# Splitting the routed experts of a perceiver kernel for fp32r, with seams by row tiles, one reciprocal for all heads and a stationary router

### What is the reference?

```python
...
    def _L1_xattn_ref(x, latents, Wq, Wkv, Wout, gm, bm, gl, bl):
        import jax, jax.numpy as jnp
        import numpy as np
        D_MODEL = 512
        D_HEAD = 64
        NHEADS = 8
        IN_DIM = D_HEAD * NHEADS
        EPS = 1e-05

        def layernorm(x, g, b):
            mu = jnp.mean(x, axis=-1, keepdims=True)
            var = jnp.var(x, axis=-1, keepdims=True)
            return (x - mu) * jax.lax.rsqrt(var + EPS) * g + b
        scale = D_HEAD ** (-0.5)
        xn = layernorm(x, gm, bm)
        ln = layernorm(latents, gl, bl)
        q = ln @ Wq
        kv_input = jnp.concatenate([xn, ln], axis=-2)
        kv = kv_input @ Wkv
        k, v = jnp.split(kv, 2, axis=-1)

        def heads(t):
            B, S, _ = t.shape
            return t.reshape(B, S, NHEADS, D_HEAD).transpose(0, 2, 1, 3)
        q, k, v = (heads(q), heads(k), heads(v))
        q = q / scale
        sim = jnp.einsum('bhid,bhjd->bhij', q, k)
        sim = sim - jax.lax.stop_gradient(jnp.max(sim, axis=-1, keepdims=True))
        attn = jax.nn.softmax(sim, axis=-1)
        out = jnp.einsum('bhij,bhjd->bhid', attn, v)
        B, H, L, dh = out.shape
        out = out.transpose(0, 2, 1, 3).reshape(B, L, H * dh)
        return out @ Wout
...
    def _L1_ffn_ref(x, router_w, rg, ru, rd, sg, su, sd):
        import jax, jax.numpy as jnp
        import numpy as np
        B, S, H = (4, 1024, 512)
        E, K = (8, 2)
        I_R, I_S = (4 * H, 8 * H)
        CAP_FACTOR = 1.25
        SCALE = 1.0
        b, s, h = x.shape
        T = b * s
        capacity = max(int(CAP_FACTOR * T / E), 1)
        xf = x.reshape(T, h)
        eps = jnp.finfo(x.dtype).eps
        xn = xf * jax.lax.rsqrt(jnp.mean(xf * xf, axis=-1, keepdims=True) + eps)
        logits = xn @ router_w.T
        probs = jax.nn.softmax(logits, axis=-1)
        topk_p, topk_i = jax.lax.top_k(probs, K)
        rw = topk_p / jnp.sum(topk_p, axis=-1, keepdims=True)
        one_hot = jax.nn.one_hot(topk_i, E, dtype=x.dtype)
        mask = one_hot.sum(1)
        wdense = (one_hot * rw[..., None]).sum(1)
        sel = mask.T.astype(bool)
        order = jnp.argsort(~sel, axis=1, stable=True)
        dispatch = order[:, :capacity]
        count = sel.sum(axis=1)
        valid = (jnp.arange(capacity)[None, :] < count[:, None]).astype(x.dtype)
        xg = xf[dispatch]
        gate = jax.nn.silu(jnp.einsum('ech,ehi->eci', xg, rg))
        up = jnp.einsum('ech,ehi->eci', xg, ru)
        eout = jnp.einsum('eci,eih->ech', gate * up, rd)
        w = jnp.take_along_axis(wdense.T, dispatch, axis=1)
        contrib = eout * (w * valid)[..., None]
        routed = jnp.zeros_like(xf).at[dispatch.reshape(-1)].add(contrib.reshape(-1, h))
        shared = jax.nn.silu(x @ sg) * (x @ su) @ sd
        return shared + SCALE * routed.reshape(b, s, h)
    x = x + _L0_xattn_ref(_layernorm(x, axis=-1), ctx_1024, ctx_1024)
    x = x + _L0_attn_ref(_layernorm(x, axis=-1), L0_attn_W_in, L0_attn_w_conv, L0_attn_b_conv, L0_attn_W_x, L0_attn_W_dt, L0_attn_b_dt, L0_attn_A_log, L0_attn_D, L0_attn_W_out)
    x = x + _L0_ffn_ref(_layernorm(x, axis=-1), L0_ffn_w1, L0_ffn_conv_w, L0_ffn_conv_b, L0_ffn_w2)
    x = x + _L1_xattn_ref(ctx_1024, _layernorm(x, axis=-1), L1_xattn_Wq, L1_xattn_Wkv, L1_xattn_Wout, L1_xattn_gm, L1_xattn_bm, L1_xattn_gl, L1_xattn_bl)
    x = x + _L1_attn_ref(_layernorm(x, axis=-1), L1_attn_gamma, L1_attn_w_qkv, L1_attn_temperature, L1_attn_w_out)
    x = x + _L1_ffn_ref(_layernorm(x, axis=-1), L1_ffn_router_w, L1_ffn_rg, L1_ffn_ru, L1_ffn_rd, L1_ffn_sg, L1_ffn_su, L1_ffn_sd)
    return x
```

### What was edited?

1. The routed expert's products become split products too. The gathered rows (`xg_hi`, `xg_lo`, 80 columns) are stationary and the weights move, so the result has the 80 places on the partitions; four transposes turn the activation back before the down product. ScalarE makes the high half of all the routed weights and VectorE the residual, in the place of the raw weights. The order of a step changes: the down product and the transposed activation of a step are used in the next one, the shared expert runs one to two steps ahead, and the expert's rows are returned in the next expert's first step. TensorE's program is written out for all experts instead of a loop. The weights come laid out so that each partition reads one run.
2. Seams go by row tiles: every stage's last product signals each row tile, and sum, statistics, inverse root, scaling and transposes follow tile by tile.
3. In the key projection the first of four maxima of a block is taken ahead of the key's residual.
4. At the end of the fourth stage the eight heads' totals are gathered on eight partitions by a selector, inverted with one reciprocal and spread again by a selector product; the output product goes head pair by head pair; the output weights are split earlier, and the fifth stage's weight loads and their split start earlier.
5. In the router's logits the router is stationary and the rows move; the result is transposed. The shared expert's first products stand between the steps of the routing. The gather of rows is made of two fp32r passes over a split `xn`.

```diff
         s6 = Map(nc, base, 229344)
-        rgu = s6("rgu", [P, 2, 2, DT, EC])
-        rd = s6("rd", [P, 2, EC // P, D])
-        sh_raw = s6("sh_raw", [P, 2, 3, D])
+        over = Map(nc, s6.at, 229344)
+        rgu_raw = over("rgu_raw", [P, 2, 2, DT, EC])
+        rd_raw = over("rd_raw", [P, 2, EC // P, D])
+        sh_raw = over("sh_raw", [P, 2, 3, D])
+        rgu_lo = s6("rgu_lo", [P, 2, 2, DT, EC], F32R)
+        rd_lo_t = s6("rd_lo", [P, 2, EC // P, D], F32R)
+        sh_lo_t = s6("sh_lo", [P, 2, 3, D], F32R)
+        at = s6.at
+        rgu_hi = s6("rgu_hi", [P, 2, 2, DT, EC], F32R)
+        over = Map(nc, at + 16384, s6.at)
+        dispatch = over("dispatch", [P, TT, NE, CAP], F32R)
...
-        weighed = s6("weighed", [P, TT, NE, CAP])
+        xg_hi = s6("xg_hi", [P, DT, NE, CAP], F32R)
+        xg_lo = s6("xg_lo", [P, DT, NE, CAP], F32R)
...
@@ -641,7 +672,8 @@
                     load_turn(q * 2 + (2 + s), 1 - s, key_turns[q, s], row_turns[q, s], scale_turns[q, s])
             load_turn(KCHUNKS - 1, 1, key_dram[last], value_dram[last], sd_dram[:, last])
 
...
+            def load_expert(e, j, i):
+                sp.dma_start(rgu_raw[:, j % 2, i].rearrange("p t n -> p (t n)"), expert_cols[e, j, i]).then_inc(rgu_loaded[i][j % 2].sem, 16)
+
+            def load_rows(e, j):
...
+            def load_turn6(e, j, later, last=False):
+                n = e * 4 + j
+                (e2, j2), (e3, j3) = ((later, k % 4) if k > 3 else (e, k) for k in (j + 2, j + 3))
+                if not last or j < 2:
+                    sp.wait_ge(*r_g(n + 1))
+                    load_expert(e2, j2, 0)
+                if not last or j < 1:
+                    sp.wait_ge(*s_down(n + 2))
+                    load_shared(e3, j3)
+                if not (first_step(e, j) or last and j == 3):
+                    sp.wait_ge(*r_down(n))
+                    load_rows(*((e, j + 1) if j < 3 else (later, 0)))
+                if not last or j < 2:
+                    sp.wait_ge(*r_u(n + 1))
+                    load_expert(e2, j2, 1)
 
             for j in range(4):
-                load_step(0, j)
...
+            with sp.Fori(1, NE - 1) as e:
                 for j in range(4):
-                    load_step(e, j)
-
-            sp.wait_ge(*s6_x(TT))
-            sp.dma_start(out.rearrange("o (t p) d -> p (o t) d", p=P), x_res[:]).then_inc(stored, 16)
...
+            def ln_scale(r, tt):
+
+                pool.wait_ge(ln_stats, r * TT + tt + 1)
+                link(pool, nc.gpsimd.tensor_scalar(ln_ve[:, tt:tt + 1], ln_mv[:, tt, 1:2], LN_EPS, None, ALU.add))
+                nc.gpsimd.tensor_tensor(ln_rstd[:, tt:tt + 1], ln_ve[:, tt:tt + 1], neg_half[:, tt:tt + 1], ALU.pow).then_inc(ln_scaled, 1)
...
+            def expert_hi(e, j, i):
+
+                act_e.wait_ge(*rgu_loaded[i][j % 2]((e * 2 + (j // 2 + 1)) * 16))
+                nc.scalar.activation(rgu_hi[:, j % 2, i], rgu_raw[:, j % 2, i], ACT.Copy).then_inc(rgu_high.sem, 1)
...
+            def expert_act(e, later, last=False):
                 for j in range(4):
                     n = e * 4 + j
-                    for half in range(2):
-                        act_e.wait_ge(*r_mm(n * 2 + (half + 1)))
-                        nc.scalar.activation(r_gate[:, half], ps[:, 0, 0:2 * CAP], ACT.Silu).then_inc(r_silu.sem, 1)
-                        if half == 0:
-                            if not (last and j == 3):
-                                shared_hi(e, j + 1) if j < 3 else shared_hi(e + 1, 0)
-                            act_e.wait_ge(*s_g(n + 1))
-                            nc.scalar.activation(s_gate[:], ps[:, 1], ACT.Silu).then_inc(s_silu.sem, 1)
-                    act_e.wait_ge(*s_mul(n + 1))
-                    nc.scalar.activation(s_act_hi[:], s_act[:], ACT.Copy).then_inc(s_ahi.sem, 1)
-                act_e.wait_ge(*r_down(e * 4 + 4))
-                nc.scalar.activation(expert_out[0:CAP, e], ps[0:CAP, 3], ACT.Copy).then_inc(eo_done.sem, 1)
-
-            expert_act(0, True, False)
+                    act_e.wait_ge(*r_g(n + 1))
+                    act_e.sem_inc(act_passed, 1)
+                    nc.scalar.activation(r_gate[0:CAP], ps[0:CAP, 0], ACT.Silu).then_inc(r_silu.sem, 1)
+                    following = (e, j + 1) if j < 3 else (later, 0)
+                    if not (last and j == 3):
+                        expert_hi(*following, 0)
+                        expert_hi(*following, 1)
+                    if j == 0 and not first_step(e, j):
+                        output_out(e - 1)
+                    if not (last and j >= 2):
+                        shared_gate(n + 2)
+                    if not (last and j >= 1):
+                        shared_hi(*((e, j + 3) if j < 1 else (later, j - 1)))
+                    if not (last and j >= 2):
+                        shared_act_hi(n + 2)
+                    act_e.wait_ge(*r_T(n + 1))
+                    nc.scalar.activation(r_act_hi[:], ps[:, 1, 0:4 * CAP].rearrange("p (k c) -> p k c", c=CAP), ACT.Copy).then_inc(r_ahi.sem, 1)
+                    if not (last and j == 3):
...
+            def ln_measure(tt, rows):
+
+                link(dve, nc.vector.bn_stats(ln_st[:, tt], rows[:, tt]))
+                nc.vector.bn_aggr(ln_mv[:, tt], ln_st[:, tt]).then_inc(ln_stats, 1)
+
+            def ln_row(n, tt, rows):
+
+                dve.wait_ge(ln_scaled, n + 1)
+                nc.vector.tensor_scalar(xn[:, tt], rows[:, tt], ln_mv[:, tt, 0:1], ln_rstd[:, tt:tt + 1],
+                                        ALU.subtract, ALU.mult).then_inc(xn_ready, 1)
+
+            def ln_rows(r, take):
 
                 for tt in range(TT):
-                    link(dve, nc.vector.bn_stats(ln_st[:, tt], rows[:, tt]))
-                    nc.vector.bn_aggr(ln_mv[:, tt], ln_st[:, tt]).then_inc(ln_stats, 1)
-                dve.wait_ge(ln_scaled, r + 1)
-                for tt in range(TT):
-                    nc.vector.tensor_scalar(xn[:, tt], rows[:, tt], ln_mv[:, tt, 0:1], ln_rstd[:, tt:tt + 1],
-                                            ALU.subtract, ALU.mult).then_inc(xn_ready, 1)
+                    take(tt)
+                    ln_measure(tt, x_res)
+                    if tt:
+                        ln_row(r * TT + tt - 1, tt - 1, x_res)
+                ln_row(r * TT + TT - 1, TT - 1, x_res)
 
...
-            def peaks(c, p, first):
-                for kt in range(KT):
+            def peaks(c, p, first, kts=range(KT)):
+                for kt in kts:
                     n = (c * PAIRS + p) * KT + kt
                     dve.wait_ge(*peak_mm(n + 1))
                     if not (first and p == 0 and kt == 0):
@@ -1566,8 +1701,9 @@
 
             def project_dve(c, s, first=False):
                 for p in range(PAIRS):
+                    peaks(c - 1, p, first, (0,))
                     keys_lo(c, s, p)
...
             with dve.Fori(1, KCHUNKS) as i:
                 add_probs(i, False)
-            weights_lo(3 + DT, wout_lo[:], wout_hi[:], wout_raw[:])
             dve.wait_ge(*s4_pv(KCHUNKS * PAIRS * KT))
             dve.wait_ge(*bv_ready(1))
...
+                dve.wait_ge(*inv_out(p + 1))
+                nc.vector.tensor_tensor(o_raw[:, p], ps[:, 4 + p], inv_rows[:, p], ALU.mult).then_inc(o_norm.sem, 1)
             for p in range(PAIRS):
                 dve.wait_ge(*o_hi(p + 1))
-                nc.vector.tensor_tensor(xT_lo[:, p], o_raw[:, p], xT_hi[:, p].bitcast(F32), ALU.subtract).then_inc(o_lo.sem, 1)
-            dve.wait_ge(*s4_out(1))
-            for tt in range(TT):
-                nc.vector.tensor_tensor(x_res[:, tt], ps[:, tt], x_res[:, tt], ALU.add).then_inc(s4_x.sem, 1)
-
-
-            dve.wait_ge(*s4_x(TT))
-            ln_rows(5)
+                nc.vector.scalar_tensor_tensor(xT_lo[:, p], o_raw[:, p], bv[:, p:p + 1], xT_hi[:, p].bitcast(F32),
+                                               ALU.add, ALU.subtract).then_inc(o_lo.sem, 1)
...
+            def unit_row(tt):
+                dve.wait_ge(*x5_rn(2 * tt + 2))
                 nc.vector.tensor_scalar(xn[:, tt], xn[:, tt], sum_sq[:, tt:tt + 1], None, ALU.mult).then_inc(xn_ready, 1)
-            qkv_lo(0)
+
+            for tt in range(TT + 2):
+                if tt < TT:
+                    dve.wait_ge(*s4_out(tt + 1))
+                    nc.vector.tensor_tensor(x_res[:, tt], ps[:, 4 + tt], x_res[:, tt], ALU.add).then_inc(s4_x.sem, 1)
+                    dve.wait_ge(*s4_x(tt + 1))
+                    ln_measure(tt, x_res)
+                if 1 <= tt <= TT:
+                    ln_row(5 * TT + tt - 1, tt - 1, x_res)
+                if tt >= 2:
+                    unit_row(tt - 2)
...
+            def expert_lo(n, j, i):
+
+                dve.wait_ge(*rgu_high(n * 2 + (i + 1)))
+                nc.vector.tensor_tensor(rgu_lo[:, j % 2, i], rgu_raw[:, j % 2, i], rgu_hi[:, j % 2, i].bitcast(F32),
+                                        ALU.subtract).then_inc(rgu_low.sem, 1)
+
...
```

(257 more changed lines are left out.)

416 lines of the change are left out of this document (244 added, 172 removed).

### What does the profiler show before the change?

The page is one execution under the profiler, slowest core; times in us unless marked ns, Lnnn a source line. Parts: engine busy times, 40 slices in busy tenths (PEclk is TensorE's granted clock), DMA queues, the critical chain, the costliest instruction groups (busy, mean ns, idle before and its releaser), DMA issues.

```text
span 2994.6 us, 36129 instructions
## 1 busy us (share of the span) xinstructions
PE 2654.0 (89%) x12663; PEld 1783.4 (60%) x12666; DVE 1653.9 (55%) x1945; ACT 917.1 (31%) x1233; POOL 522.3 (17%) x333
## 2 busy tenths in 40 slices
PE   6999978666654799999989999999496899999999
PEld 5888857422222566666654444444375777888885
DVE  5566553499977477777776666666534222222221
ACT  2222243433333222222215555555232111111110
POOL 4566530165620311111100000000000000000000
PEclk9999999888876899999989999999797999999999
DMA  6232313300011123334222232221113266666660
GB/s 239 89 122 112 86 57 103 126 7 7 4 56 72 56 113 137 143 126 154 103 94 85 87 125 84 115 96 42 56 56 110 98 208 207 208 208 210 209 207 32
DMA packets 142637, 333.39 MB, mean 111 GB/s; under 512 B 20106, under 2 KB 53078, under 8 KB 122596
## 3 DMA queue, kind: packets, MB, share of 16 engines
q1 hardware_dynamic: 139636, 311.40, 29.5%
q10 hardware_dynamic: 2928, 21.04, 1.8%
HBM read 273.52 MB, written 58.89 MB: 111 GB/s over the span
## 4 chain that ended last, share of the span: by engine, by line
PE 62%; DVE 12%; issue 3%; ACT 1%; POOL 1%; DVEq 0%; DMA 0%; ACTq 0%; SPq 0%
PE ps L2090 9%; PE ps L1801 9%; PE ps L2099 8%; PE ps L1803 8%; PE ps L1802 8%; PE ps L2261 8%; DVE ps L1396 5%; PE ps L2290 4%; PE ps L2030 3%; DVE peak L1564 2%; PE ps L2308 1%; PE ps L1942 1%; PE ps L1899 1%; DVE wT_lo L1406 1%; PE ps L2237 1%
## 5 line engine op out<-in xcount | busy, mean ns | idle before, releaser
L1606 DVE TENSOR_TENSOR sums<-sums,pT 128x1024 f32<-128x1024 f32 x272 | 333.2, 1225 | 202.5 <-ACT pT L1117 197.3
L1564 DVE SCALAR_TENSOR_TENSOR peak<-ps,rs_all,peak 128x1024 f32<-128x1024 f32 x272 | 348.6, 1282 | 42.0 <-PE ps L2030 15.1
L1117 ACT ACTIVATE pT<-ps,rs_all 128x1024 f32<-128x1024 f32 x272 | 288.5, 1112 | 241.2 <-DVE sums L1606 213.5
L2099 PE MATMUL ps<-pT,values 128*64 128x512 f32 x1088 | 263.2, 605 | 0.0
L1899 PE MATMUL ps<-read,ident 128*128 128x512 f32 x256 | 160.0, 732 | 93.8 <-DVE read L1400 93.6
L2261 PEld LDWEIGHTS ps<-xgT,rgu 128*128 128x128 f32 x2048 | 238.4, 192 | 6.9 <-issue 2.0
L2261 PE MATMUL ps<-xgT,rgu 128*128 (+1 forms) x2048 | 236.3, 274 | 1.8 <-issue 1.8
L1777 DVE TENSOR_TENSOR r_act<-ps,r_gate 128x160 f32<-128x160 f32 x64 | 20.8, 325 | 354.5 <-ACT r_gate L1214 354.5
L756 POOL TENSOR_TENSOR drive<-x_conv,bc_all 128x1024 f32<-128x1024 f32 x64 | 150.7, 2356 | 228.7 <-PE ps L1803 120.8
L1899 PEld LDWEIGHTS ps<-read,ident 128*128 128x128 f32 x256 | 45.2, 211 | 199.5 <-DVE read L1400 180.5
L1396 DVE TENSOR_TENSOR_SCAN ps<-ps,drive 128x512 f32<-128x512 f32 x128 | 156.2, 1220 | 2.2 <-ACT ps L987 2.2
(11 more groups left out here) (402 smaller groups left out, 5639.7 us busy)
## 6 DMA issues: line engine op xcount, KB each, us to landing
rgu<-in_L_ffn_rg SPq DMA_DIRECT2D x32, 1024.0 KB, 5.2
rgu<-in_L_ffn_ru SPq DMA_DIRECT2D x32, 1024.0 KB, 7.4
rd<-in_L_ffn_rd SPq DMA_DIRECT2D x32, 1024.0 KB, 5.8
key_rows<-key_hi SPq DMA_DIRECT2D x17, 1024.0 KB, 3.9
key_rows<-key_lo SPq DMA_DIRECT2D x17, 1024.0 KB, 5.9
value_rows<-values SPq DMA_DIRECT2D x17, 1024.0 KB, 8.8
ctxT_raw<-in_ctx_T SPq DMA_DIRECT2D x16, 1024.0 KB, 4.9
ctx_raw<-in_ctx SPq DMA_DIRECT2D x16, 1024.0 KB, 6.7
```

Source lines behind the costliest of these rows:

```text
L1117: nc.scalar.activation(pT[:, kt], ps[:, kt % 2 * 2:kt % 2 * 2 + 2], ACT.Exp, scale=rs_all[:, bass.ds(c * KT + kt, 1)]).then_inc(s4_exp.sem, 1)
L1564: nc.vector.scalar_tensor_tensor(peak[:, p], ps[:, kt % 2 * 2:kt % 2 * 2 + 2], rs_all[:, bass.ds(c * KT + kt, 1)], peak[:, p], ALU.mult, A ...
L1606: nc.vector.tensor_tensor(sums[:, p], sums[:, p], pT[:, kt], ALU.add).then_inc(s4_sum.sem, 1)
L2099: done = nc.tensor.matmul(ps[e * DK:(e + 1) * DK, 4 + p], values[:, s, kt, h * DK:(h + 1) * DK], pT[:, kt, e], start=start and kt == 0, st ...
```

### How fast was the old version?

| what | value |
|---|---|
| median of 3 runs | 3001.35 us (2997.07 to 3001.59) |
| the profiled execution: time, span | 2996.41 us, 2994.6 us |
| PE busy | 2654.0 us (89%) |
| PEld busy | 1783.4 us (60%) |
| DVE busy | 1653.9 us (55%) |
| ACT busy | 917.1 us (31%) |
| POOL busy | 522.3 us (17%) |
| mean granted TensorE clock | 0.941 |
| DMA | 333.39 MB, mean 111 GB/s |

### Faster or slower?

Change in run time: -3.9%.

The changed kernel takes 2883.08 us (median; 2882.05 to 2884.07), against 2999.21 us for the kernel before over the same runs: a ratio of 0.9613, 95% interval 0.9596 to 0.9629. That is 116 us less; 84 were forecast.

| stretch of the span | before, us | after, us | difference |
|---|---|---|---|
| start to the first maximum of the fourth stage | 1045.5 | 1042.9 | -2.6 |
| first to last maximum | 506.9 | 490.0 | -16.9 |
| last maximum to last sum of probabilities | 539.6 | 539.6 | 0.0 |
| last sum to the fifth stage's first product | 60.1 | 47.1 | -13.0 |
| from there to the fifth stage's last residual sum | 143.5 | 145.5 | +2.0 |

The account below looks back on a forecast made before the run. TensorE was taken to bind the expert stage, the last 640 us. Experts 32, routing and gather 19, end of cross attention 15 and seams 18 made 84 us less: 2917 us, 8 in 10 between 2875 and 2955.

Parts of the forecast that it names:

- The split of the routed experts: Expert stage: 36 split products and four transposes replace the routed part of 10.4 us a step; 32 us less.
- The step that was mis-sized: Expert stage: the routed part of a step gets 1.0 us shorter, in each of 32 steps, 32 us.
- 36 split products: Expert stage, new routed part of a step: 0.236 us each, 8.5 us.
- The four transposes: Expert stage, new routed part of a step: two passes each at 0.11 us a pass, 0.9 us.
- That VectorE would keep up: Expert stage: with the residuals VectorE has 11 us in a step of some 17.5, off the path if order holds.
- The strongest way to a slower kernel: Expert stage: ScalarE's copy, VectorE's residual and TensorE wait in turn; 20.5 us a step, 3013 us; slower 0.04.
- the maxima taken ahead: Maxima moved ahead: they give almost nothing.
- The single reciprocal: End of the cross attention: three of four reciprocals of 3.36 us go, 10 us.
- The early load of the fifth stage's weights: End of the cross attention: the next weights start before the seam, put at 5 us.
- Six seams: Residual sums, statistics and scalings handed on row by row go under other work; about 3 us each, 18 us.
- The routing and the end of the sixth stage: Shorter gather and 14 us of shared products filling routing waits, less 4 us for the last expert's chain: 19 us.
- The gather: Ahead of the experts: the gather falls from 18.94 to some 9.5 us.

### Why the time fell by more than was forecast

The forecast had the direction, and its time of 2917 us was 34 us too high. Point by point:

**The split of the routed experts is the main cause: 65 of the 116 us.** TensorE bound these steps before and after, almost without a gap: it was busy for 648.6 of 653 us before and for 523.6 of 526 us after. A step fell from 18.82 to 16.79 us, 2.03 us in each of 32 steps. With one plain float32 product put in the place of each three fp32r passes, all else kept, a step took 18.86 us and the kernel 65.1 us more. A plain product of 512 columns takes 3.44 / 4 = 0.86 us (four products are a group of eight passes, 3.44 us in the chain), three fp32r passes 3 x 0.227 = 0.68. The Trainium skill, "FP8 and Floating Point Precision", section "TensorE Precision Notes", puts true FP32 at four passes through the array; the trace agrees, as 0.86 us is 3.8 times the 0.227 us of one fp32r pass. The split also needs the new orientation, in which the weights move, 512 columns at a time. In the old one an up half was 32 passes of 80 moving columns, 3.48 / 32 = 0.11 us each. Three passes for two would be 48, some 5.2 us if a pass cost the same (an estimate from these rows, not tried), where the new half takes 12 x 0.227 = 2.7 us. So neither the orientation nor, by this estimate, the split pays alone.

**The step that was mis-sized: a gain of 1.0 us a step, 32 us in all, was forecast for the split, and 2.0 us, 65 us, came.** The mechanism was right, and two terms of the new step were too dear. The 36 split products were priced at 0.236 us each, 8.5 us, from a group of twelve that follows a float32 group and contains the join behind it; in a run of split products one takes 0.227 us, 8.2 us in all. The four transposes were priced at 0.9 us, from passes that load 128 columns of weights for 80 moving ones and with two passes each; the trace has one pass each, and together they shift the next product by 0.23 us. So the routed part of a step is 16.79 - 36 x 0.227 = 8.6 us where 9.4 were forecast, and that of the old one 18.82 - 8.2 = 10.6 where 10.4 were. 0.8 and 0.2 us are the missing 1.0 us.

**That VectorE would keep up** held. It got three residuals of 2.29 us a step beside 1.76 us for the shared block, was busy for 323 of 526 us, 10.3 us a step where 11 were forecast, and TensorE stood 0.7 us in the whole stage before the routed up products. The strongest way to a slower kernel, TensorE, ScalarE and VectorE waiting in turn in every step, did not come.

**That the maxima taken ahead give almost nothing was wrong: they give 17 to 18 us,** the second largest part, and the forecast put them at nothing without a reason. In each of 64 blocks of the key projection VectorE takes four maxima, and each frees the banks of the comparison after the next. With the first maximum behind the key's residual (0.69 us, which itself waits for ScalarE's copy), the second ended late: in the block looked at TensorE waited 0.31 us for it and loaded the weights of the fourth comparison 0.05 us behind its end. So every second group of two comparisons took 1.00 instead of 0.75 us. With the order put back, and all else of the change kept, the kernel took 2901.52 us, 18.4 us more, and a block 7.53 instead of 7.26 us. That VectorE was busy for only 76% of the time there (227 of 300 us) did not show this. The rows of before that showed it were TensorE's waits for the maxima, 14.6 us on its products and 51.6 us on its weight loads, 12.0 and 34.5 us after the change; the forecast used neither.

**The single reciprocal gave nothing, where 10 us were forecast.** Three of four reciprocals of 3.36 us went, but the totals into eight partitions took 7.1 us for sixteen passes where 64-partition halves had taken 3.6, and the products that spread the inverses took 7.2 us, at a granted clock of 0.50 (1.2 GHz): TensorE had stood 3.5 us waiting for the reciprocal, and the clock had fallen meanwhile. With four reciprocals back, and everything else of the change kept, the kernel took 2878.87 us, 4.2 us less, with intervals that overlap: no gain for certain, perhaps a small loss. The forecast priced what left and not what came.

**The early load of the fifth stage's weights was put at 5 us and measured 4.4** (2887.44 us with the load late; the intervals overlap). From the last sum of probabilities to the fifth stage's first product the change saved 13.0 us, of which the load is 3.6 us by the trace. By the marks of both traces 2.5 of the 13.0 us lie ahead of the output product, 2.2 in it, which now hands on its first row tile before the others are done, and 8.3 between the first residual sum and the fifth stage's first product. That leaves 4.7 us for the seam besides the load, and 4.7 us for the end of the attention, where 10 were forecast. Apart from the load and the reciprocal, nothing of this was undone by itself, so which edit gave it is not shown.

**Six seams at 3 us, 18 us in all, were too much; by the traces some 10 came.** The first four brought 2.6 us, the one behind the fourth stage 4.7, the one behind the fifth 2.7. With whole-seam order on VectorE in the first normalisation and the seams behind stages one, two and five, the kernel took 2886.57 us, 3.5 us more, with intervals that overlap. Its trace has no loss in the first two seams, 2.7 us in the last, and 3.7 us in the fifth stage, whose products were not edited and whose mean granted clock was 0.88 against 0.90; so of the 3.5 us an unknown part is the clock. VectorE's own work sets a seam: per row tile a residual sum of 0.69, statistics of 0.70 and 0.18 and a scaling of 0.43 us, 2.0 us, while TensorE ends a row tile every 0.7 to 1.3 us behind the first two stages: only what lies ahead of its last product can hide. Behind the fifth stage the row tiles end 5.4 us apart, and there the order by tiles saves something.

**The routing and the end of the sixth stage, put at 19 us, gave 80.8 - 65 = 16 us,** the 2.7 us of the last seam among them, and 2.2 us behind the last residual sum, where the rows are stored one tile at a time. The gather took 12 instead of the 9.5 us expected. The stationary router and the shared products between the steps of the routing were not undone by themselves. A new wait is there too: ScalarE's copy of the second shared block, ahead of the softmax in its program, ended the chain's wait for a load of 11.9 us. The chain that ended last in the changed kernel:

```profile
2268.02 11.90 DMA sh_raw<-in_s_parts
2279.94 1.50 ACT sh_hi L1268
...
2283.81 0.24 ACT probs L1305
```

ScalarE stood 0.84 us for that load. In the kernel with whole seams it did not have to wait for it, and from the start of its copy of the logits to the softmax it took 4.3 us instead of 5.3: the wait costs about 1 us.

In sum, by the spans: 65 (experts) + 17 (maxima) + 13 (end of the fourth stage and its seam) + 16 (rest of the sixth stage) + 2.6 (ahead of the maxima) + 2.2 (end) - 2 (fifth stage) = 114 us. The forecast lacked 33 us in the experts and 17 in the maxima. It had some 5 us for the reciprocals, 8 for the seams, 6 for the routing and 1 for the load that did not come. That its time still lay within 34 us is in part luck, as misses of 50 us one way and 20 the other cancelled.

### What carries over to other kernels?

Where TensorE binds, price plain float32 against three fp32r passes: with 512 moving columns it was a quarter dearer here (0.86 against 0.68 us), and ScalarE and VectorE made the halves for nothing, as they had room; take the price of a product from a run of its own kind, since a group that follows another kind contains the join. An engine with time to spare can still cost by its order: look at what each of its results frees, and put first what lets another engine go on. When a dear operation is made once instead of four times, add up what gathers and spreads its operands before calling it a gain, and at the clock that the wait for it leaves.

### What did the runs show of the hardware?

Plain float32 products of 64 stationary columns that write the two halves of the output partitions in turn took half as long as products into one place. The timeline of PE, of before (sixteen passes of totals into halves) and of after (twelve and four passes into eight partitions):

```profile
2093.55 3.60 PE L2125 MATMUL ps<-sums,ones 128*64 128x512 f32 x16
```

```profile
2072.41 5.32 PE L2314 MATMUL ps<-sums,one_head 128*8 128x512 f32 x12
...
2079.53 1.89 PE L2314 MATMUL ps<-sums,one_head 128*8 128x512 f32 x4
```

Per pass this is 0.23 against 0.44 us, for the same 512 columns at full clock. Eight stationary columns in one place were as dear as 80 (0.43 us a pass in plain float32 products of 512 columns with the gathered rows stationary). The Trainium skill, "TensorEngine Tiling (Array Packing)", section "When to Use Tiling", has twofold column tiling where the left operand's free dimension is 64, here the 64 stationary columns; by that rule, the trace agrees for products that alternate between the halves, and shows none of it for eight columns that share one place.

TensorE's clock was low behind its waits. In the changed kernel TensorE's granted clock was 0.50 from 2085 to 2095 us, behind the reciprocal, and 0.55 from 2110 to 2120 us, behind the seam; the first products of the fifth stage ran at 0.43 instead of 0.23 us, and that stage took 2.0 us more than before, though its products are the same. In the kernel before, the low clock fell on the seam's transposes (0.50 from 2140 to 2150 us) and was over when the products came (0.97 from 2150 to 2160 us). By these rows the shorter seam gave part of its gain back to the clock.
